# One fused attention and expert kernel: Wk ahead on ScalarE's DMA queue, two more warm-up products, bias rows summed sooner, ScalarE's order in slot 11, and a small store one slot later

## The chip, the cores and the metric

The kernel runs on one core of one Trainium2 chip. The metric is the device time of one execution in microseconds, as the median of the runs shown. Matrix products run on TensorE (PE; its weight loads are listed as PEld), elementwise work on VectorE (DVE), ScalarE (ACT) and GpSimd (POOL). DMA transfers are issued by SyncE (SP) and by ScalarE, each from a queue of its own that is served in order.

## What is computed

The inputs are 2048 rows `x` and 2048 rows of context, 1024 wide, in 16 blocks of 128 rows. All of it is float32.

```python
def attend(text, features):                 # text = layernorm(x), features = ctx
    Q = text @ Wq + bq
    K = features @ Wk + bk
    attn = softmax(Q @ K.T / sqrt(1024))    # within a block of 128 rows
    return attn @ features
x = x + tanh(g_xattn) * attend(layernorm(x), ctx)
def experts(h):                             # 64 experts of rank 8, 16 chosen by a router
    scores = (h @ router_w.T) @ keys.T
    gate = softmax over the 16 largest scores, 0 elsewhere
    return ((h @ A.T) * gate) @ B.T * 2
x = x + tanh(g_ffn) * experts(layernorm(x))
```

## The kernel before

Each operand of a large product is split into a high part (rounded, written by ScalarE) and a low part (the remainder, written by VectorE or GpSimd); one product becomes three, high by high, high by low and low by high. Waits are written out by hand with semaphores, and every engine works through one fixed list of instructions, so an instruction that waits holds up everything behind it on its engine. The same holds for the DMAs on SP's queue and on ScalarE's.

**Front.** Ten products of a tile of ones (`L1479`) run first, as warm-up. Eight narrow products of the router's two factors follow (`L1483`, result in bank 7 of PSUM, from where VectorE copies it to `r_rows`, `L1086`).

**Stage one** (`L1512`) multiplies Wk by the row-centred Wq into M. It has two halves of eight steps k; a step takes 128 rows of Wk and of Wq and issues 24 products of 128x512. For each k SP loads Wq's rows (`L336`, two buffers), ScalarE sums them (`L713`), VectorE makes the mean (`L1074`), ScalarE writes Wk's and Wq's high parts (`L692`, `L722`), GpSimd Wk's low part (`L566`) and VectorE Wq's (`L1081`). Beside that VectorE accumulates two bias rows: `add_to_v` (`L1066`, `L1068`) adds Wk's rows times bq to `v_bc`, and `L1087`, `L1089` add Wq's rows times bk to `acc_u`. The first of these needs the small constants `small`, the last DMA on ScalarE's queue. SP loads Wq's rows for k = 2 only when VectorE has done Wq's low parts and `acc_u` of k = 0. The first part of Wk is on ScalarE's queue too, behind the router's factors `rw` and `kt`.

**Stage two** (`L1544`) is 14 slots (two times seven, a Strassen scheme) of four chunks of twelve products, M times the context's transpose. Chunk k of a slot reads `ring[k]`, whose high part ScalarE writes and whose low part VectorE writes for the next slot as soon as the slot before has used it (`split_right`). In slot 0, after chunk 0, `biases` sums the columns of u (`L1557`), and after chunk 2 `bias_rows` sums v over the partitions (`L1566`); ScalarE then copies the rows back to `v_bc` (in `copy`, `L692`), and its next work, `ring[1]` of slot 1, stands behind that copy. VectorE takes the results out of PSUM (`L1170` to `L1202`) and forms the dot products of the context rows with v (`c_column`, `L1206`).

**Slot 11** holds the first softmax. `scores(0)` (`L1585`) runs after chunk 1; then ScalarE adds the bias to c (`take_cb`), VectorE makes the logits (`softmax_head`), ScalarE the exponentials (`exp`), PE the transposed probabilities (`L1600`, after chunk 3), and both split them (`split_pt`). In the same slot ScalarE splits the experts' left factor `art_raw` into `art` (`split_art`), eight pieces of 128x576: 512 columns from A and 64 that belong to the router and come out of `r_scratch`; it waits for both kinds of load together:

```python
                if s == 11:
                    act.wait_ge(art_in, 64)
                    act.wait_ge(c_done, 15)
                    split_art(range(4))
```

SP loads the context rows of the first attended block, `load_cn(0, 0)`, only when the ring's last chunk of slot 12 has been split (`ring_lo`), because they share memory. In slot 13, after chunk 0, PE attends (`attend`, `L1609`); it waits there for VectorE's results of slot 12 (`L1195`). All of c, 16 rows of 128, is stored to `c_scratch` by SP in slot 11 (`L489`) and read back in pairs of rows (`load_cb`, `L398`) from slot 13 on.

**Stage three** is a loop over eight pairs of blocks: scores, softmax, attention, the second layernorm, the experts' first product (`L1630`), top-16 gate, and the second product (`L1649`, again seven Strassen products). `experts_in` of pair 0 waits for GpSimd's low parts of `art` (`ar_lo`).

## Time and profile before

| | us |
|---|---|
| median of 3 runs | 519.36 |
| lowest and highest run | 518.82, 520.19 |
| the profiled execution's own time | 518.56 |
| its span (first to last instruction) | 516.8 |
| PE busy in the span | 507.0 |
| VectorE, ScalarE, GpSimd busy | 344.5, 271.2, 264.0 |

The span is what the views are measured in; it starts at the first instruction, and 1.8 us of the execution's time lie outside it. Busy times are sums over the span and PE's ends are modelled, so its 98 per cent says that it seldom waits, and not that it runs at its peak.

### The profile page before, as it was taken

What the parts mean: (1) busy time and instruction counts of PE and PEld (TensorE: products, weight loads), DVE (VectorE), ACT (ScalarE), POOL (GpSimd) and SP (SyncE); (2) the same over time, 40 slices, a digit from 0 to 9 for tenths busy, and PEclk for the clock granted to TensorE, in tenths of its full rate; (3) what the DMA queues carried; (4) which work ended last, traced back from release to release, by engine and by line L of the source; (5) the groups of instructions that cost most, each with busy time, mean ns of one, the idle gap of its engine ahead of it and who ended that gap; (6) DMA issues with size and microseconds to landing.
All of it is one profiled execution on the core that took longest, in us unless ns stands there. A gap on an engine that the chain in (4) does not pass through costs nothing.

```text
span 516.8 us, 7763 instructions
## 1 busy us (share of the span) xinstructions
PE 507.0 (98%) x2799; PEld 444.3 (86%) x2799; DVE 344.5 (67%) x749; ACT 271.2 (52%) x500; POOL 264.0 (51%) x211
## 2 busy tenths in 40 slices
PE   8999999999999999999799999999999999999997
PEld 7888888887888888887689998999989899998986
DVE  4788637269999757987856855473654646545683
ACT  4664768646665446536564744445445354553420
POOL 2222447319587000049747574929659294783900
PEclk7999999999999999999999999999999999999999
DMA  5888780022276979797899541734719156230103
GB/s 168 275 259 299 271 306 0 0 82 82 82 238 201 313 282 344 254 309 270 298 345 332 177 149 41 261 131 148 256 62 304 74 169 231 84 120 22 61 22 143
DMA packets 52246, 96.47 MB, mean 187 GB/s; under 512 B 5200, under 2 KB 24928, under 8 KB 52080
## 3 DMA queue, kind: packets, MB, share of 16 engines
q1 hardware_dynamic: 50416, 90.39, 51.0%
q10 hardware_dynamic: 1792, 5.58, 3.3%
q8 instruction: 22, 0.36, 0.3%
q14 instruction: 16, 0.13, 0.1%
HBM read 76.82 MB, written 19.14 MB: 186 GB/s over the span
## 4 chain that ended last, share of the span: by engine, by line
PE 67%; DVE 18%; DMA 7%; issue 3%; ACT 3%; SPq 1%; ACTq 0%; DVEq 0%
PE ps L1630 19%; PE ps L1512 17%; PE ps L1649 13%; DVE ring L1036 6%; PE ps L1585 4%; PE ps L1609 4%; PE ps L1544 3%; PE ps L1618 2%; PE ps L1766 2%; DMA g_scratch<-a 2%; DVE cbuf L1206 2%; DVE a L1036 2%; DMA art_raw<-r_scratch 2%; DMA xbuf<-in_x 1%; PE ps L1638 1%
## 5 line engine op out<-in xcount | busy, mean ns | idle before, releaser
L1544 PE MATMUL ps<-ring,lhs 128*128 128x512 f32 x672 | 154.5, 390 | 1.0 <-DVE ring L1036 0.7
L1544 PEld LDWEIGHTS ps<-ring,lhs 128*128 128x128 f32 x672 | 125.7, 188 | 28.2 <-DVE ring L1036 1.1
L1630 PE MATMUL ps<-art,xnt 128*128 128x288 f32 x768 | 107.1, 297 | 0.5 <-DVE xnt L1036 0.4
L1630 PEld LDWEIGHTS ps<-art,xnt 128*128 128x128 f32 x768 | 103.3, 189 | 1.7 <-DVE xnt L1036 0.6
L1512 PE MATMUL ps<-wq,wk 128*128 128x512 f32 x384 | 90.1, 398 | 1.6 <-ACT wq L722 1.6
L1512 PEld LDWEIGHTS ps<-wq,wk 128*128 128x128 f32 x384 | 74.0, 193 | 17.4 <-ACT wk L692 1.7
L1649 PE MATMUL ps<-bt,zs 128*128 128x512 f32 x294 | 69.5, 390 | 0.0
L1649 PEld LDWEIGHTS ps<-bt,zs 128*128 128x128 f32 x294 | 54.6, 188 | 11.0
L566 POOL TENSOR_TENSOR lhs<-lraw,lhs 128x512 fp32r<-128x512 f32 x24 | 41.4, 1753 | 29.2 <-DVE lraw L1036 19.7
L1036 DVE TENSOR_TENSOR ring<-bq,ring 128x512 fp32r<-128x512 f32 x40 | 44.2, 1133 | 14.4 <-ACT ring L692 14.4
L566 POOL TENSOR_TENSOR wk<-wk_raw,wk 128x512 fp32r<-128x512 f32 x16 | 25.6, 1600 | 50.1 <-ACT wk L692 50.1
L566 POOL TENSOR_TENSOR cn<-cn_raw,cn 128x512 fp32r<-128x512 f32 x32 | 40.8, 1307 | 12.5 <-ACT cn L692 12.5
L566 POOL TENSOR_TENSOR a<-a,a 128x512 f32<-128x512 f32 x8 | 12.4, 1578 | 60.4 <-DVE a L1036 60.4
L692 ACT ACTIVATE ring<-bq 128x512 fp32r<-128x512 f32 x40 | 24.5, 626 | 32.1 <-PE ps L1544 31.8
L1036 DVE TENSOR_TENSOR xs<-ps,xs 128x512 f32<-128x512 f32 (+3 forms) x28 | 20.2, 726 | 24.7 <-POOL xs L566 14.8
L566 POOL TENSOR_TENSOR o_e<-o_u,o_e 128x512 f32<-128x512 f32 x6 | 7.7, 1286 | 50.0 <-DVE o_u L1036 50.0
L1238 DVE SCALAR_TENSOR_TENSOR xs<-ps,att_scale,xs 128x1024 f32<-128x1024 f32 x16 | 20.5, 1284 | 15.0 <-PE ps L1609 15.0
L1585 PE MATMUL ps<-gb,xt 128*128 128x128 f32 x256 | 30.0, 275 | 0.0
L692 ACT ACTIVATE xnt<-ps 128x512 fp32r<-128x512 f32 x32 | 17.4, 596 | 23.7 <-PE ps L1618 23.6
L1585 PEld LDWEIGHTS ps<-gb,xt 128*128 128x128 f32 x256 | 29.4, 192 | 0.1
L836 ACT ACTIVATE xn<-xs,x_mean 128x1024 f32<-128x1024 f32 x16 | 18.5, 1153 | 19.3 <-DVE x_mean L1241 19.3
L847 ACT ACTIVATE xn<-xs,x_shift,rs 128x1024 f32<-128x1024 f32 x15 | 18.6, 1242 | 17.6 <-DVE x_shift L1036 17.6
(160 smaller groups left out, 768.5 us busy)
## 6 DMA issues: line engine op xcount, KB each, us to landing
bq<-in_ctx_t SPq DMA_DIRECT2D x8, 1024.0 KB, 9.4
g_scratch<-a SPq DMA_DIRECT2D x8, 1024.0 KB, 8.2
xt<-in_x_t SPq DMA_DIRECT2D x8, 1024.0 KB, 7.1
gb<-g_scratch SPq DMA_DIRECT2D x8, 1024.0 KB, 9.2
xs<-in_x SPq DMA_DIRECT2D x16, 512.0 KB, 4.4
cn_raw<-in_ctx SPq DMA_DIRECT2D x16, 512.0 KB, 5.9
out_x<-xs SPq DMA_DIRECT2D x31, 256.0 KB, 2.0
xbuf<-in_x ACTq DMA_DIRECT2D x10, 512.0 KB, 3.9
```

Source lines behind the costliest of these rows:

```text
L566: return nc.gpsimd.tensor_tensor(out_, a, b, op)
L692: nc.scalar.activation(out_, in_, ACT.Copy).then_inc(sem_, 1)
L836: nc.scalar.activation(xn[:], x_of(p, i), ACT.Square, bias=x_mean[:, i:i + 1], accum_out=x_var[:, i:i + 1]).then_inc(sq_done, 1)
L847: nc.scalar.activation(xn_of(p, i)[:], x_of(p, i), ACT.Identity, bias=x_shift[:, i:i + 1], scale=rs2[:, i:i + 1]).then_inc(xn_set, 1)
L1036: return nc.vector.tensor_tensor(out_, a, b, op)
L1238: nc.vector.scalar_tensor_tensor(xj, ps[:, b:b + 2, :], att_scale[:, 1, i:i + 1], xj, ALU.mult, ALU.add, accum_out=x_sum[:, i:i + 1]).then ...
L1512: last = nc.tensor.matmul(ps[:, b, :], wk[:, n % 3, a, j * P:(j + 1) * P], wq[:, c, k, h * H2:(h + 1) * H2], start=(k == 0 and q == 0), st ...
L1544: last = nc.tensor.matmul(ps[:, s % 2 * 4 + b, :], lhs[m][:, a, k, b * P:(b + 1) * P], ring[:, k, c, :], start=(k == 0 and q == 0), stop=( ...
L1585: last = nc.tensor.matmul(ps[:, b, cols], xt[:, k, cols], gb[:, k, cols], start=(k == 0), stop=(k == KD - 1))
L1609: last = nc.tensor.matmul(ps[:, b + h, :], pt[:, a, i, :], c_t[:, c, h * H2:(h + 1) * H2], start=(q == 0), stop=(q == 2))
L1630: last = nc.tensor.matmul(ps[:, 2 * i + h, 0:ZC], xnt[i][:, a, k, :], art[:, c, k, h, :], start=(n < 2), stop=(n >= 46))
L1649: last = nc.tensor.matmul(ps[:, b, :], zs[:, Z_OF[m], a, k, :], bt[m][:, c, k, :], start=(k == 0 and q == 0), stop=(k == 1 and q == 2))
```

## The change

Five edits are made together.

1. On ScalarE's queue the first part of Wk is issued first, then `rw`, then `small`; `kt` moves to SP's queue, behind the two loads of Wq for k = 0. PE runs twelve warm-up products instead of ten. VectorE's `add_to_v(0)`, with its wait for `small`, moves behind Wq's low parts of k = 0.
2. `bias_rows` runs right behind `biases`, before chunk 1 of slot 0.
3. `split_art` copies A's 512 columns alone and waits for A's two loads alone; the router's columns of all eight pieces are copied in one instruction at the end of slot 11 behind a semaphore of their own (`ra_in`), and GpSimd's low parts are split the same way, so that PE waits for nine of them and not eight.
4. In slot 11 ScalarE's order after `take_cb` was: pieces 4 and 5, `exp`, c's bias, `ring[2]`, `split_pt`, pieces 6 and 7. It becomes: c's bias, piece 4, `ring[2]`, `exp`, `split_pt`, pieces 5 to 7, the router's columns.
5. SP stores c to `c_scratch` in slot 13, behind that slot's store of results, and not in slot 11.

```diff
--- before.py
+++ after.py
@@ -217,7 +217,8 @@
 
         gb_in, xt_in = sem("gb_in"), sems("xt_in", 2)
         cn_in, xs_in = sems("cn_in", 2), sems("xs_in", 2)
-        art_in, r_done, r_set, ar_hi, ar_lo = (sem(n) for n in ("art_in", "r_done", "r_set", "ar_hi", "ar_lo"))
+        art_in, ra_in, r_done, r_set, ar_hi, ar_lo = (
+            sem(n) for n in ("art_in", "ra_in", "r_done", "r_set", "ar_hi", "ar_lo"))
         ct_done, ct_set, spill_st, cb_in = (sem(n) for n in ("ct_done", "ct_set", "spill_st", "cb_in"))
         bt_in, bt_hi, bt_lo = sems("bt_in", 7), sem("bt_hi"), sem("bt_lo")
         sc_done, cb_set, max_done, exp_done, pt_done, pt_hi, pt_lo = (
@@ -337,6 +338,8 @@
                         .then_inc(wq_in[k % 2][h], 16)
                 if k > 0:
                     load_wk(k)
+                else:
+                    sp.dma_start(kt[:], keys_t).then_inc(rk_in, 16)
                 if k == 2:
                     sp.wait_ge(r_set, 1)
                     sp.dma_start(r_d, r_rows[:].rearrange("p k h e -> p (k h e)")).then_inc(spill_st, 16)
@@ -475,7 +478,7 @@
                     sp.wait_ge(spill_st, 16)
                     for h in range(2):
                         sp.dma_start(art_raw[:, :, h, NB // 2:ZC],
-                                     r_d.rearrange("p (k h e) -> p k h e", k=KD, h=2)[:, :, h, :]).then_inc(art_in, 16)
+                                     r_d.rearrange("p (k h e) -> p k h e", k=KD, h=2)[:, :, h, :]).then_inc(ra_in, 16)
                     sp.wait_ge(ring_lo, 4 * (7 + P5) + 4)
                     load_xt(1)
                 if s == 11:
@@ -485,9 +488,9 @@
                     sp.wait_ge(sc_done, 1)
                     load_cn(0, 1)
                     load_gb(1)
+                if s == 13:
                     sp.wait_ge(ct_set, 1)
                     sp.dma_start(c_d, ct[:]).then_inc(spill_st, 16)
-                if s == 13:
                     sp.wait_ge(sl_done, Q4 * 13)
                     load_bt(P5)
                     load_bt(P4)
@@ -616,7 +619,11 @@
 
             for k in range(KD):
                 pool.wait_ge(ar_hi, k + 1)
-                tt(art[:, 1, k, :, :], art_raw[:, k, :, :], f(art[:, 0, k, :, :]), ALU.subtract).then_inc(ar_lo, 1)
+                tt(art[:, 1, k, :, 0:NB // 2], art_raw[:, k, :, 0:NB // 2], f(art[:, 0, k, :, 0:NB // 2]),
+                   ALU.subtract).then_inc(ar_lo, 1)
+            pool.wait_ge(ar_hi, KD + 1)
+            tt(art[:, 1, :, :, NB // 2:ZC], art_raw[:, :, :, NB // 2:ZC], f(art[:, 0, :, :, NB // 2:ZC]),
+               ALU.subtract).then_inc(ar_lo, 1)
             split_cn(0, 1)
             split_cn(0, 0)
 
@@ -691,9 +698,8 @@
             def copy(out_, in_, sem_):
                 nc.scalar.activation(out_, in_, ACT.Copy).then_inc(sem_, 1)
 
+            act.dma_start(wk_raw[:, 0, :], wk_d[0:P, 0:H2]).then_inc(wk_in[0], 16)
             act.dma_start(rw[:], router_w).then_inc(rk_in, 16)
-            act.dma_start(kt[:], keys_t).then_inc(rk_in, 16)
-            act.dma_start(wk_raw[:, 0, :], wk_d[0:P, 0:H2]).then_inc(wk_in[0], 16)
             act.dma_start(small[:], smalls).then_inc(const_in, 16)
 
             def split_wk(n):
@@ -858,7 +864,7 @@
 
             def split_art(ks):
                 for k in ks:
-                    copy(art[:, 0, k, :, :], art_raw[:, k, :, :], ar_hi)
+                    copy(art[:, 0, k, :, 0:NB // 2], art_raw[:, k, :, 0:NB // 2], ar_hi)
 
             for s in range(NS):
                 pr, m = divmod(s, 7)
@@ -877,7 +883,7 @@
                 if s + 1 < NS:
                     split_right(s + 1, 0)
                 if s == 11:
-                    act.wait_ge(art_in, 64)
+                    act.wait_ge(art_in, 32)
                     act.wait_ge(c_done, 15)
                     split_art(range(4))
                 if s == 12:
@@ -910,18 +916,22 @@
                     split_cn(0, 0)
                 if s == 11:
                     take_cb()
-                    split_art(range(4, 6))
-                    exp(0)
                     act.wait_ge(ct_done, 1)
                     nc.scalar.activation(ct[:], ps[0:NT, 1, 0:P], ACT.Identity, bias=uk[0:NT, KD:KD + 1])\
                         .then_inc(ct_set, 1)
-                if s + 1 < NS:
+                    split_art(range(4, 5))
+                    split_right(12, 2)
+                    exp(0)
+                if s + 1 < NS and s != 11:
                     split_right(s + 1, 2)
                 if s < NT - XEARLY:
                     load_x(XEARLY + s)
                 if s == 11:
                     split_pt(0)
-                    split_art(range(6, KD))
+                    split_art(range(5, KD))
+
+                    act.wait_ge(ra_in, 32)
+                    copy(art[:, 0, :, :, NB // 2:ZC], art_raw[:, :, :, NB // 2:ZC], ar_hi)
 
             def split_bt(m):
                 act.wait_ge(bt_in[m], 16)
@@ -1073,8 +1083,8 @@
                 dve.wait_ge(sum_done, 2 * k + 2)
                 nc.vector.tensor_scalar(neg_mean_w[:, k:k + 1], row_sum_w[:, k, 0:1], row_sum_w[:, k, 1:2], -1.0 / D,
                                         ALU.add, ALU.mult).then_inc(mean_done, 1)
-                dve.wait_ge(const_in, 16)
-                add_to_v(k)
+                if k > 0:
+                    add_to_v(k)
                 for h in range(2):
                     dve.wait_ge(wq_hi, 2 * k + h + 1)
                     cols = slice(h * H2, (h + 1) * H2)
@@ -1082,6 +1092,8 @@
                                                    f(wq[:, 0, k, cols]), ALU.add, ALU.subtract).then_inc(wq_lo, 1)
 
                 if k == 0:
+                    dve.wait_ge(const_in, 16)
+                    add_to_v(k)
                     dve.wait_ge(r_done, 1)
                     nc.vector.tensor_copy(r_rows[:].rearrange("p k h e -> p (k h e)"), ps[:, 7, :]).then_inc(r_set, 1)
                     nc.vector.tensor_scalar(acc_u[:], raw, bk_c[:, 0:1], None, ALU.mult).then_inc(u_acc, 1)
@@ -1475,7 +1487,7 @@
         @block.tensor
         def _(pe):
             pe.wait_ge(ones_set, 1)
-            for _ in range(10):
+            for _ in range(12):
                 nc.tensor.matmul(ps[:, 6, 0:P], ones[:], ones[:], start=True, stop=True)
 
             pe.wait_ge(rk_in, 32)
@@ -1653,10 +1665,9 @@
 
             slot_chunk(0, 0)
             biases()
+            bias_rows()
             for k in range(1, Q4):
                 slot_chunk(0, k)
-                if k == 2:
-                    bias_rows()
             for s in range(1, NS):
                 for k in range(Q4):
                     slot_chunk(s, k)
@@ -1682,7 +1693,7 @@
             for p in range(NPAIR - 1):
                 q = p - 1
                 if p == 0:
-                    pe.wait_ge(ar_lo, KD)
+                    pe.wait_ge(ar_lo, KD + 1)
                 experts_in(p, 0, range(0, 8))
                 if p == 1:
                     transpose_z(0, 0)
```

## Rows read from the trace of the kernel before

**Rows 1.** Waits of PE: engine, line, who released it; total us, times, longest.

```profile
PE ps L1609 <- DVE a L1195: 2.7, 1, 2.7
PE ps L1512 <- ACT wq L722: 1.6, 1, 1.6
...
PE ps L1544 <- DVE ring L1036: 0.7, 1, 0.7
...
PE ps L1544 <- DVE pt L1036: 0.4, 1, 0.4
```

**Rows 2.** Chain that ended last, 0 to 99 us: start, us, what.

```profile
1.65 5.34 DMA wk_raw<-in_wk
...
7.65 0.62 ACT wq L722
...
8.41 90.07 PE ps L1512 x384
```

**Rows 3.** Timeline, 0 to 26 us: start, us, engine, line, instruction.

```profile
0.74 0.42 ACTq L694 DMA_DIRECT2D rw<-in_router_w  x1
...
0.99 3.94 PE L1479 MATMUL ps<-ones 128*128 128x128 f32 x20 [0.99 <-POOL ones L568]
...
4.86 1.99 PE L1483 MATMUL ps<-kt,rw 16*128 16x64 f32 x16
...
5.38 0.21 DVE L1074 TENSOR_SCALAR neg_mean_w<-row_sum_w 128x1 f32<-128x1 f32 x1 [5.38 <-ACT sum_junk L713]
...
7.69 1.60 DVE L1066 TENSOR_SCALAR v_bc<-wk_raw,small 128x512 f32<-128x512 f32 x1 [2.09 <-DMA small<-in_smalls]
...
9.21 1.40 DVE L1081 SCALAR_TENSOR_TENSOR wq<-wq_raw,neg_mean_w,wq 128x512 fp32r<-128x512 f32 x2
...
11.14 1.39 DVE L1087 TENSOR_SCALAR acc_u<-wq_raw,small 128x1024 f32<-128x1024 f32 x1
...
12.62 0.80 SPq L336 DMA_DIRECT2D wq_raw<-in_wq  x2
...
18.35 1.29 POOL L566 TENSOR_TENSOR wk<-wk_raw,wk 128x512 fp32r<-128x512 f32 x1 [6.37 <-ACT wk L692]
```

**Rows 4.** Windows of PE in the front: busy (instructions), granted clock, DMA.

```profile
6.90:8.40 1.50, 0.00 (x0) 0.68 0.92 369
8.40:14.20 5.80, 5.79 (x14) 0.50 0.10 37
```

**Rows 5.** Timeline, 97 to 126 us.

```profile
109.62 1.03 ACT L692 ACTIVATE v_bc<-ps 128x1024 f32<-128x1024 f32 x1 [6.30 <-PE ps L1566]
...
111.19 0.69 DVE L1036 TENSOR_TENSOR ring<-a,ring 128x512 fp32r<-128x512 f32 x1 [4.67 <-ACT ring L692]
...
124.75 1.77 DVE L1036 TENSOR_TENSOR ring<-bq,ring 128x512 fp32r<-128x512 f32 x1
```

**Rows 6.** Chain that ended last, 228 to 262 us.

```profile
223.07 7.75 DMA art_raw<-r_scratch
...
240.95 1.89 DVE ring L1036
...
242.86 5.65 DMA cn_raw<-in_ctx
```

**Rows 7.** Timeline, 213 to 300 us, and SP alone, 230 to 272 us.

```profile
230.85 2.41 ACT L692 ACTIVATE art<-art_raw 128x576 fp32r<-128x576 f32 x4 [5.16 <-DMA art_raw<-r_scratch]
...
247.47 8.75 SPq L374 DMA_DIRECT2D g_scratch<-a  x2
...
257.96 1.10 SPq L398 DMA_DIRECT2D c_bc<-c_scratch  x1
...
260.37 1.21 SPq L389 DMA_DIRECT2D cn_raw<-in_ctx  x2
...
269.62 1.06 ACT L692 ACTIVATE cn<-cn_raw 128x1024 fp32r<-128x1024 f32 x1 [0.20 <-DMA cn_raw<-in_ctx]
```

**Rows 8.** Tile g_scratch, 240 to 270 us, its three stores.

```profile
DMA to landing us min/median/max: 5.2/6.9/10.1
```

## The prediction

> **What bounds the kernel now.** I read the waits of PE first: an edit that shortens a wait of another engine counts only where PE's own time moves. Apart from start and end, PE waits in four places that the change comes near [rows 1]: 1.6 us ahead of the first product of stage one, 0.7 in slot 2 for the ring, 0.4 in slot 12 for the split probabilities, and 2.7 ahead of the first attention. Everywhere else PE has its next product at hand, and the time is PE's work and its clock.
>
> The chain of the front comes second. It goes from Wk's first load, issued at 1.65 and landed 5.34 later, over ScalarE's copies to the first product at 8.41, and from there through 384 products without a break [rows 2]. The windows then show what that start costs beyond the 1.6 us: PE idles from 6.85 to 8.41 behind the router's products [rows 3], the granted clock falls in that stretch to a mean of 0.68, and it is 0.50 (1.2 GHz) until 14.2, in which 14 products take 5.8 us [rows 4]. The other 370 take 90.07 - 5.8 = 84.3 us [rows 2, 4], 0.228 each, at 2.4 GHz. So 14 products took 2.6 us more than they would have.
>
> Last I read the chain around slot 11. Its links before the 2.7 us wait are no products: the router's load, VectorE's split of the ring's last chunk, then the context load that this split releases [rows 6].
>
> **The front (edit 1).** When can the first product start? Two paths.
>
> PE's own: ten warm-up products took 3.94 us and ended at 4.9 [rows 3]. Two more cost 0.45 (if the last ones run at the higher clock, at about 0.22 each) to 0.79 (two of the mean 0.394). The router's eight take 1.99 us [rows 3], so PE is free at 7.3 to 7.65.
>
> The data: Wk is issued at the time that `rw` was, 0.74 instead of 1.65 [rows 2, 3]. If it still needs 5.34 us it lands at 6.1, 0.91 earlier, and the first product is due at 7.5. If it comes sooner it shares the engines with Wq's loads: its 256 KB at 369 GB/s [rows 4] are 0.7 us, by which the sums of Wq, and the mean that stood at 5.6 [rows 3], come later; then the first product is due about 7.0 to 7.4. I take 7.45, between both paths, a gain of 0.95.
>
> The Trainium skill ("DMA: Bandwidth & Descriptors", Rules for kernel authors) says that spreading transfers over queues buys no bandwidth and saves only the time of issue. By that rule the whole gain at the start is 0.91, against my 0.95.
>
> With no gap behind the router's products I expect the clock to hold: minus 2.6. Start and clock make 3.55. But PE can only be as early as the data of the next steps. In the kernel before, step 0 ends at 14.2 + 10 x 0.228 = 16.5, step 1 at 21.95, and step 2 needs Wk's low part, ready at 18.35 + 1.29 = 19.64 [rows 3]: a margin of 2.3. That data comes from loads which SP issues at 12.62, when VectorE has done `acc_u` of step 0 at 12.53 [rows 3]. VectorE's list between 7.69 and 12.53 is 4.84 us of work with no pause, begun by a wait for `small` of 2.09. Moving `add_to_v(0)` lets VectorE begin with Wq's low parts, at the first copy of Wq, about 7.2. The list is the same but for overlap with GpSimd: `L1066` took 1.60 beside GpSimd's split, and it is the pair of `L1081` (1.40) that would now stand beside it; I take 4.6 us. `acc_u` then ends at 11.8, 0.7 earlier (bounds 0.4, if the list stays 4.84 and starts at 7.3, to 1.2, if it starts at 6.9 and shrinks to 4.4). So step 2 can start 2.3 + 0.7 = 3.0 us earlier than now, less than 3.55. **Front: -3.0** (bounds -0.95, if all products of that stretch run at 1.2 GHz again, to -3.55).
>
> `kt` on SP costs that queue about 0.4 us of issue ahead of Wq's second loads, which ScalarE sums only behind its copies of step 0 [rows 2]; without that cover 0.4 would fall on step 1. For the steps behind step 2 I charge nothing: PE has no wait there now [rows 1], and their loads hang on VectorE's and GpSimd's work of the steps before, which moves along.
>
> **The bias rows (edit 2).** The four products are moved, not removed: zero for PE. What moves is ScalarE's copy of v: it waited 6.30 us, to 109.62, with `ring[1]` of slot 1 behind it [rows 5]. Now it runs two chunks earlier, 24 x 0.228 = 5.5 us; `ring[1]` then waits for chunk 1 alone, one chunk (2.7) and the copy's 1.03 sooner, and VectorE's list of slot 1 (the sum for P3, three splits, then the operands of slot 3) can begin some 3.7 us sooner. But ScalarE's next ring chunks wait for PE, so only about 1 us of that reaches the late split at 124.75, which holds PE by 0.7 [rows 1, 5]. Against it: GpSimd's left splits, which need that sum, start as much earlier, and a split on VectorE takes 1.77 beside GpSimd and 0.69 alone [rows 5]. Bounds: 0.7, and 0.2 if the slower splits eat two thirds. **-0.6.**
>
> The Trainium skill ("GPSIMD Engine Reference", Specifications) says why: GpSimd shares its SBUF interfaces with VectorE's instructions of two SBUF inputs. By that rule two of slot 1's splits grow by 1.08 each, and the wait would go by 0.2 rather than 0.6.
>
> **Slot 11 (edits 3 and 4).** ScalarE waits 5.16 us, to 230.85, for the router's load alone [rows 6, 7]; A's loads were issued ahead of it. With the wait on A, pieces 0 to 3 and `ring[1]` are done before the scores end, so c's bias and VectorE's logits follow the scores directly, some 2.5 us earlier. That gain dies at PE: `ring[2]` now stands ahead of `exp` and needs chunk 2 of slot 11, and the transposed probabilities stand behind chunk 3. What is left there is the 0.4 us wait and the small pause ahead of the transposes.
>
> Behind it stands the 2.7 us wait. Its chain starts at VectorE's last ring split of slot 12, 240.95 + 1.89, which lets SP load the context, 5.65 us [rows 6]. VectorE reaches that split about 1.5 us sooner, but now ScalarE is late for it: behind `split_pt` come pieces 5 to 7 and the router's columns, four copies of about 0.55 (four of 576 columns took 2.41 [rows 7]), where there were two. I put VectorE's split at 240.6 and its end at 0.5 us earlier. Bounds: 1.4 earlier if GpSimd is quiet and the split takes 0.69; 0.2 later if ScalarE comes at 241.2. PE's own 0.4 is earned only as a longer wait for attention. **-0.5.**
>
> **c's store (edit 5).** SP's store moves behind the results' store that is issued just ahead of 256.2 [rows 7], and the read of c waits for its landing. It lands behind that store, in 5.2 to 10.1 us [rows 8]: 261.4 to 266.3. Queued behind this wait on SP: c's read (now 257.96), two loads of x, two context loads (now 260.37), the last Strassen store and a load of B. The first of those context rows is the tightest: ScalarE waited 0.20 us for it at 269.62 [rows 7], so it took 9.2 from issue, while the one of [rows 6] took 5.65; 3.6 us of it were queue. At 5.2, SP is 3.5 late, and the queue covers it. **+0.2** (bounds 0 and 4.8).
>
> **Sum.** -3.0 - 0.6 - 0.5 + 0.2 = -3.9. The profiled execution, 518.56 us, would become 514.7. It lies 0.8 under the median of the three runs, 519.36, so I forecast 515.5 for the median.
>
> **The rivals.**
> *The clock falls again.* The router's narrow products might count for little, so that the clock drops once more in the first steps. For it: now it fell soon after them [rows 4]. Against: the gap that followed them is gone. If half of the stretch is slow, the front gives 0.95 + 1.3 = 2.25 and the time is 516.3; if all of it, 517.5.
> *The front does not move.* Twelve warm-ups at 1.2 GHz to the end and the router's products behind them would bring PE free only at 8.2 to 8.4, whatever Wk does, with the clock still to rise. Front -0.3, time 518.2: no change that counts.
> *Slot 11 gives more.* The last ring split comes 1.4 us early and the front its 3.55: 513.8.
> *c's store comes late (slower).* If it lands as the slowest of [rows 8], at 266.3, SP is 8.4 us late; the context load then needs its bare 5.65 from 268.8 and lands at 274.4, 4.8 later, and the second softmax with PE's transposes stands behind ScalarE's copy of it. -4.1 + 4.8: 520.1. It decides from 4.1 us of lateness on, a landing at 265.6; from 5.7 on the loss is over 0.3 per cent.
>
> **Chances.** A measurement of this kernel tells about 0.3 per cent, 1.56 us, from no change. The forecast, with own range 514.0 to 516.2: 0.54. Clock falls again: 0.25. Front does not move: 0.10. More: 0.06. Late store: 0.05. Faster is the first, nearly all of the second and the fourth: 0.84; same 0.13; slower 0.03 (the late store past its point). The range of 8 in 10 runs from 513.4, near the case with more, to 518.0, which takes in both cases of the clock and leaves out most of the unmoved front and of the late store.
>
> **What the profile would show.** Right: the wait of 1.6 us at `L1512` gone; first product of stage one at 7.2 to 7.6; granted clock 1.0 from there to 20 us; `acc_u` of step 0 ending near 11.8 and a small wait of PE (about 0.5) ahead of step 2; no PE wait in slots 2 and 12; a wait of about 2.7 still ahead of attention; the pair's context row landing within 0.3 of its old distance from attention. Wrong: a clock of 0.5 behind the router's products, a first product past 8, a PE wait at the second pair's transposes, or a context load in slot 12 issued later than before against PE's chunks.

## The result and the profile after

The changed kernel takes 515.38 us (median of 20 runs, 513.03 to 519.47), the kernel before 519.14 (20 runs, 514.91 to 521.13): ratio 0.9939, interval 0.9916 to 0.9962. The profiled execution took 514.6 us with a span of 512.8, against 518.56 and 516.8. The forecast was 515.5, from a sum of -3.9 us; the two profiled executions differ by 3.96. That agreement is luck, of errors that cancel: the front gave 0.8 instead of 3.0, slot 11 gave 2.1 instead of 0.5 and the bias rows 1.0 instead of 0.6.

Where the time went is read from the starts of PE's products, the same products in both traces (us):

| kernel | first of stage one | slot 0 | slot 3 | slot 11 | attention | second transposes | end |
|---|---|---|---|---|---|---|---|
| before | 8.41 | 98.32 | 134.87 | 222.13 | 254.57 | 275.19 | 516.77 |
| after | 8.88 | 97.49 | 133.07 | 220.11 | 250.44 | 271.19 | 512.79 |

The differences of the pieces: up to slot 0 -0.83, slots 0 to 2 -0.97, slots 3 to 10 -0.22, slot 11 to the first attention -2.11, from there to the transposes of the second pair's probabilities +0.13, the rest +0.02. They add up to -3.98.

The waits of PE after the change (engine, line, releaser; total, times, longest in us):

```profile
PE ps L1621 <- DVE a L1207: 1.2, 1, 1.2
PE ps L1491 <- POOL ones L571: 1.0, 1, 1.0
PE ps L1495 <- DMA kt<-in_keys_t: 0.9, 1, 0.9
PE ps L1642 <- DVE xnt L1046: 0.4, 1, 0.4
```

Against [rows 1], the waits in slots 2 and 12 are gone, attention's wait fell from 2.7 to 1.2, and the 1.6 ahead of stage one became 0.9 ahead of the router's products, for `kt`.

The front, in the timeline of 0 to 26 us (start, us, engine, line, instruction):

```profile
0.74 0.41 ACTq L701 DMA_DIRECT2D wk_raw<-in_wk  x1
0.99 4.89 PE L1491 MATMUL ps<-ones 128*128 128x128 f32 x24 [0.99 <-POOL ones L571]
...
1.65 0.42 SPq L342 DMA_DIRECT2D kt<-in_keys_t  x1
...
6.60 0.63 ACT L719 ACTIVATE sum_junk<-wq_raw 128x512 f32<-128x512 f32 x1 [0.56 <-DMA wq_raw<-in_wq]
6.81 2.14 PE L1495 MATMUL ps<-kt,rw 16*128 16x64 f32 x16 [0.92 <-DMA kt<-in_keys_t]
7.23 0.61 ACT L699 ACTIVATE wk<-wk_raw 128x512 fp32r<-128x512 f32 x1
7.36 0.21 DVE L1084 TENSOR_SCALAR neg_mean_w<-row_sum_w 128x1 f32<-128x1 f32 x1 [7.36 <-ACT sum_junk L719]
...
8.88 17.37 PE L1524 MATMUL ps<-wq,wk 128*128 128x512 f32 x69
...
11.32 1.40 DVE L1099 TENSOR_SCALAR acc_u<-wq_raw,small 128x1024 f32<-128x1024 f32 x1
...
12.81 0.80 SPq L337 DMA_DIRECT2D wq_raw<-in_wq  x2
```

Wk is issued first, but ScalarE copies it only at 7.23, with no wait of its own, behind the two sums of Wq that now end at 7.32. The mean stands at 7.36, where it stood at 5.38 [rows 3]. Wk lands 4.9 us after its issue, at 5.6 (7.0 before), and what ScalarE waits for is Wq, whose first two loads land at 5.3 and 6.6 where its sums began at 3.92 and 4.63 before. The router's products begin at 6.81 instead of 4.86. So the first product comes at 8.88, 0.47 later than before.

The windows of PE there (stretch; busy and instructions; granted clock; DMA):

```profile
8.50:12.00 3.50, 3.50 (x11) 0.51 0.10 40
12.00:20.00 8.00, 8.00 (x37) 1.00 0.73 228
```

The clock fell again, right behind the router's products, but only from 8.52 to 11.94 (before 7.45 to 14.28). From 8.88 to 11.94 at 1.2 GHz PE gets through about seven products, where it had 14 [rows 4]. Stage one takes 88.61 from its first product to slot 0, instead of 89.91.

Slot 0 in the timeline of 97 to 126 us, against [rows 5]:

```profile
103.34 1.03 ACT L699 ACTIVATE v_bc<-ps 128x1024 f32<-128x1024 f32 x1 [0.85 <-PE ps L1578]
...
106.73 0.69 DVE L1046 TENSOR_TENSOR ring<-a,ring 128x512 fp32r<-128x512 f32 x1 [1.04 <-ACT ring L699]
```

The copy of v comes 6.28 earlier, its wait fell from 6.30 to 0.85, and VectorE's split behind it comes 4.5 earlier; 0.83 of each is the front's.

The chain ahead of attention, 235 to 256 us (start, us, what):

```profile
239.36 0.74 DVE a L1194
...
244.71 2.24 DVE ring L1046 x2
...
247.79 1.28 DVE ring L1046 x2
249.07 1.33 DVE a L1207 x2
250.44 3.02 PE ps L1621 x12
```

The context load that stood in this chain [rows 6] is no longer in it: it is VectorE's list alone, eight results from 239.36 on, four ring splits, two more results. The same stretch and what follows in the timeline:

```profile
226.80 2.19 ACT L699 ACTIVATE art<-art_raw 128x512 fp32r<-128x512 f32 x4 [3.13 <-DMA art_raw<-in_a_t]
...
238.43 1.00 DVE L1046 TENSOR_TENSOR ring<-bq,ring 128x512 fp32r<-128x512 f32 x1 [0.79 <-ACT ring L699]
...
239.46 0.33 SPq L392 DMA_DIRECT2D cn_raw<-in_ctx  x1
...
242.92 1.07 ACT L699 ACTIVATE cn<-cn_raw 128x1024 fp32r<-128x1024 f32 x1 [1.48 <-DMA cn_raw<-in_ctx]
...
252.14 0.50 SPq L493 DMA_DIRECT2D c_scratch<-ct  x1
...
257.45 0.34 SPq L401 DMA_DIRECT2D c_bc<-c_scratch  x1
...
266.19 1.06 ACT L699 ACTIVATE cn<-cn_raw 128x1024 fp32r<-128x1024 f32 x1 [0.93 <-DMA cn_raw<-in_ctx]
```

Counted from the start of slot 11, ScalarE's first copies of A stand at 6.7 (8.7 before), VectorE's last ring split of slot 12 at 18.3 (18.8) and its end at 19.3 (20.7), since it took 1.00 instead of 1.89. The context is there 3.5 us after its issue, instead of 5.65. Counted from attention, c is read at 7.0 instead of 3.4, and ScalarE waits 0.93 for the context row at 266.19, where it waited 0.20 [rows 7].

### The profile page after: what moved, and what is told of

The parts are those of the page before. It is cut to its first block, busy times and chain, and to the rows that moved or that the text cites. A ratio compares the mean times of both kernels' runs of the same rounds, so it can differ in the third digit from the quotient of the medians.

```text
span 512.8 us, 7773 instructions
## 1 busy us (share of the span) xinstructions
PE 506.3 (99%) x2803; PEld 444.7 (87%) x2803; DVE 338.0 (66%) x749; ACT 271.6 (53%) x501; POOL 262.0 (51%) x212
## 4 chain that ended last, share of the span: by engine, by line
PE 92%; DVE 4%; DMA 1%; ACT 1%; issue 1%; SPq 0%; DVEq 0%; ACTq 0%
PE ps L1556 27%; PE ps L1642 19%; PE ps L1524 17%; PE ps L1661 13%; PE ps L1597 5%; PE ps L1621 4%; PE ps L1630 2%; PE ps L1777 2%; PE ps L1650 1%; DMA kt<-in_keys_t 1%; DVE ring L1046 1%; DVE a L1194 1%; DVE a L1200 1%; DVE xs L1250 1%; ACT art L699 0%
## 5 line engine op out<-in xcount | busy, mean ns | idle before, releaser
L1524 PE MATMUL ps<-wq,wk 128*128 128x512 f32 x384 | 88.8, 394 | 0.0
L569 POOL TENSOR_TENSOR lhs<-lraw,lhs 128x512 fp32r<-128x512 f32 x24 | 38.8, 1653 | 29.9 <-DVE lraw L1046 16.1
L1046 DVE TENSOR_TENSOR ring<-bq,ring 128x512 fp32r<-128x512 f32 x40 | 39.8, 1025 | 13.7 <-ACT ring L699 13.6
L569 POOL TENSOR_TENSOR cn<-cn_raw,cn 128x512 fp32r<-128x512 f32 x32 | 40.8, 1307 | 10.2 <-ACT cn L699 10.2
L1046 DVE TENSOR_TENSOR xs<-ps,xs 128x512 f32<-128x512 f32 (+3 forms) x28 | 20.2, 726 | 24.8 <-POOL xs L569 14.8
L842 ACT ACTIVATE xn<-xs,x_mean 128x1024 f32<-128x1024 f32 x16 | 18.5, 1154 | 18.1 <-DVE x_mean L1253 18.1
```

The lines of the kernel that those rows point to most:

```text
L569: return nc.gpsimd.tensor_tensor(out_, a, b, op)
L842: nc.scalar.activation(xn[:], x_of(p, i), ACT.Square, bias=x_mean[:, i:i + 1], accum_out=x_var[:, i:i + 1]).then_inc(sq_done, 1)
L1046: return nc.vector.tensor_tensor(out_, a, b, op)
L1524: last = nc.tensor.matmul(ps[:, b, :], wk[:, n % 3, a, j * P:(j + 1) * P], wq[:, c, k, h * H2:(h + 1) * H2], start=(k == 0 and q == 0), st ...
```

## The experiments

Each is an edit of the changed kernel. Every kernel has one trace, so a piece of a trace is compared below with the same piece in all kernels that share its code. The times are medians; the ratio is to the kernel before, in runs that alternate with it. "Attention" is its start counted from the start of slot 11.

### One part undone at a time

Edit 1 undone (queue order, `kt`, ten warm-ups, `add_to_v` early):

```
...
-            act.dma_start(wk_raw[:, 0, :], wk_d[0:P, 0:H2]).then_inc(wk_in[0], 16)
             act.dma_start(rw[:], router_w).then_inc(rk_in, 16)
+            act.dma_start(kt[:], keys_t).then_inc(rk_in, 16)
+            act.dma_start(wk_raw[:, 0, :], wk_d[0:P, 0:H2]).then_inc(wk_in[0], 16)
...
-            for _ in range(12):
+            for _ in range(10):
```

> The changed kernel with edit 1 undone (ScalarE's queue as before with rw, kt, Wk, small; ten warm-up products; add_to_v(0) ahead of Wq's low parts); edits 2 to 5 stay. Theory A, read from the two traces: edit 1 brought the first product 0.5 us later and not earlier, and what stage one gained, 0.8 us, is the clock alone. Then this kernel lies about 0.8 us above the changed one, some 3.2 us under the kernel before, with its first product at 8.4 and PE's waits after 100 us as in the changed kernel. Rival, the prediction's sizes: the front is worth 3.0 us, and this kernel is only about 0.9 us faster than the one before.

515.99 us (12 runs; before 518.88), ratio 0.9952 [0.993, 0.9975]. Slot 0 starts at 98.63, 1.14 later than in the changed kernel; PE waits 1.9 ahead of stage one and the clock is low from 7.63 to 14.46, much as before. The first product comes at 8.87 and not at the expected 8.4, though this front is that of the kernel before: so the changed kernel's 8.88 is not shown to be later than the old order's. All of edit 1 is worth about 1 us, a third of the 3.0.

Edit 2 undone:

```
-            bias_rows()
             for k in range(1, Q4):
                 slot_chunk(0, k)
+                if k == 2:
+                    bias_rows()
```

> The changed kernel with edit 2 undone (bias rows after chunk 2 of slot 0). Theory A: the wait in slot 2 and the short pauses around it come back, and slot 3 begins 1.0 us later against the end of stage one than in the changed kernel. Rival, the prediction: 0.6 us. Rival two: with the other edits in place the late copy of v costs nothing, and slot 3 begins where it does in the changed kernel.

517.24 us (12), 0.9971 [0.9948, 0.9994]. The wait of 0.7 for the ring is back, and slots 0 to 2 take 36.55 us as in the kernel before, against 35.58 in every kernel with the edit. It is worth 0.97 there, more than the 0.6 of the sum: the whole wait and the short pauses around it. This trace also has a wait of 0.8 for the second pair's probabilities (attention to second transposes 21.59 instead of 20.75); its chain goes over c's store, issued at 252.6 and 6.01 in landing.

Edits 3 and 4 undone (A and the router's columns awaited together, split in one; ScalarE's old order):

```
-                    act.wait_ge(art_in, 32)
+                    act.wait_ge(art_in, 64)
...
-                    split_art(range(4, 5))
-                    split_right(12, 2)
-                    exp(0)
+                    split_art(range(4, 6))
+                    exp(0)
```

> The changed kernel with edits 3 and 4 undone (art's pieces with the router's columns in them, one wait for all four loads, ScalarE's old order in slot 11). Theory A: attention begins about 2.1 us later against the start of slot 11 than in the changed kernel, since the last ring split of slot 12 comes late again and the context load behind it takes over 5 us. Rival, the prediction: 0.5 us, with most of the rest a longer wait of PE ahead of attention in both.

517.63 us (12), 0.9966 [0.9936, 0.9996]. Attention at 32.04 (32.44 before, 30.33 after): the part is worth 1.7 in the trace. VectorE's first result stands at 240.58 instead of 239.36, or, from the start of slot 11, at 20.2 instead of 19.25. That is 0.95 of the 1.7; the rest is in the four ring splits behind it, 5.20 us here and 4.44 after the change, and they take 5.52 in a kernel that keeps these edits. PE waits 2.3 for attention, and behind that wait the clock falls from 252.48 to 255.9, which the changed kernel's profile doesn't show: attention to second transposes takes 22.20 instead of 20.75.

Edit 4 alone undone (order as before, A still awaited alone):

```
-                    act.wait_ge(ct_done, 1)
-                    nc.scalar.activation(ct[:], ps[0:NT, 1, 0:P], ACT.Identity, bias=uk[0:NT, KD:KD + 1])\
-                        .then_inc(ct_set, 1)
-                    split_art(range(4, 5))
-                    split_right(12, 2)
-                    exp(0)
+                    split_art(range(4, 6))
+                    exp(0)
+                    act.wait_ge(ct_done, 1)
...
```

> The changed kernel with ScalarE's old order in slot 11 (pieces 4 and 5, exp, c's bias, ring chunk 2, split_pt, pieces 6 and 7, then the router's columns), with the wait for A's loads alone kept: edit 3 without edit 4. Theory A: almost all of slot 11's 2.1 us is the removed wait for the router's load; attention begins within 0.4 us of the changed kernel's, 30.0 to 30.7 us after slot 11's start. Rival: the order is what counts (ring chunk 2 ahead of exp, VectorE's splits earlier), and attention comes 31.5 us or more after slot 11's start.

515.22 us (12), 0.9945 [0.9922, 0.9968]. Attention at 29.75. In its timeline:

```profile
227.46 2.19 ACT L699 ACTIVATE art<-art_raw 128x512 fp32r<-128x512 f32 x4 [3.66 <-DMA art_raw<-in_a_t]
...
238.05 0.69 DVE L1045 TENSOR_TENSOR ring<-bq,ring 128x512 fp32r<-128x512 f32 x1 [1.16 <-ACT ring L699]
```

The last ring split of slot 12 ends at 238.74, 18.5 from the start of slot 11, with the old order of ScalarE. That is 0.8 earlier than the 19.3 of the changed kernel, and the same 19.3 stands in all eleven traces with the new order, which puts one more copy of A ahead of ScalarE's part of this split. So the wait on A alone gives all that was gained there; at this split the new order loses 0.8, and in the times it gives nothing that these runs can tell.

Edit 5 undone (c stored in slot 12):

```
+                    sp.wait_ge(ct_set, 1)
+                    sp.dma_start(c_d, ct[:]).then_inc(spill_st, 16)
                 if s == 13:
-                    sp.wait_ge(ct_set, 1)
-                    sp.dma_start(c_d, ct[:]).then_inc(spill_st, 16)
```

> The changed kernel with edit 5 undone (c stored by SP in slot 11). Theory A: the context load of slot 12 is issued by SP at the same place, since that wait is longer than the store; ScalarE's wait of 0.93 us for the context row of the second pair falls back to about 0.2, and PE's second transposes of probabilities come about 0.1 us earlier against attention: 0.1 us faster than the changed kernel, which the times can't tell. Rival: the store in slot 11 delays the context load (it lands in 3.5 us in the changed kernel and took 5.65 before), so that attention comes 1 to 2 us later.

514.29 us (12), 0.9941 [0.9912, 0.9971]. Attention at 29.49, second transposes 20.65 behind it, 0.1 less than after the change. But the kernels with edit 1 and with edit 4 undone keep the later store and have 20.62 and 20.65, so this 0.1 is not shown to be the store's; the times can't tell the two kernels apart. Two lines of this trace bear on slot 11 (below):

```profile
241.88 2.56 POOL L569 TENSOR_TENSOR cn<-cn_raw,cn 128x512 fp32r<-128x512 f32 x2
...
244.71 1.88 DVE L1046 TENSOR_TENSOR ring<-bq,ring 128x512 fp32r<-128x512 f32 x3
```

### What in edit 1 works

The DMA order of the kernel before, with twelve warm-ups and the moved `add_to_v`:

```
...
-            act.dma_start(wk_raw[:, 0, :], wk_d[0:P, 0:H2]).then_inc(wk_in[0], 16)
             act.dma_start(rw[:], router_w).then_inc(rk_in, 16)
+            act.dma_start(kt[:], keys_t).then_inc(rk_in, 16)
+            act.dma_start(wk_raw[:, 0, :], wk_d[0:P, 0:H2]).then_inc(wk_in[0], 16)
```

> The changed kernel with the DMA queues of the front as before (ScalarE: rw, kt, Wk, small; nothing of kt on SP); twelve warm-up products and the moved add_to_v(0) stay. Theory A: kt behind Wq's loads on SP, and Wk beside Wq's loads, are what makes the router's products start at 6.8 instead of 4.9 and Wq's sums end at 7.3 instead of 5.3. Undone, the router's products follow the warm-up at about 5.7, Wq's sums end near 5.3 again, and Wk's landing (about 7.0) sets the first product at 8.4 or earlier: about 0.4 us earlier than in the changed kernel, and acc_u of step 0 earlier than 12.5. Rival: the front's loads land about 0.5 us apart from one execution to the next whatever the order, and the first product comes at 8.4 to 8.9 in all orders.

514.62 us (11; before 518.59), 0.9932 [0.9908, 0.9955]. The front in its timeline, and a window of PE:

```profile
5.27 0.21 DVE L1083 TENSOR_SCALAR neg_mean_w<-row_sum_w 128x1 f32<-128x1 f32 x1 [5.27 <-ACT sum_junk L718]
...
6.38 1.99 PE L1494 MATMUL ps<-kt,rw 16*128 16x64 f32 x16
...
7.24 0.63 ACT L697 ACTIVATE wk<-wk_raw 128x512 fp32r<-128x512 f32 x1 [2.00 <-DMA wk_raw<-in_wk]
...
8.62 16.63 PE L1523 MATMUL ps<-wq,wk 128*128 128x512 f32 x65 [0.25 <-ACT wq L727]
...
9.75:13.10 3.35, 3.35 (x10) 0.50 0.00 0
```

The mean is back at 5.27, and ScalarE waits 2.00 for Wk, but it copies Wk at 7.24 either way (7.23 after the change). The new order of the loads only exchanged which of the two is late; slot 0 starts at 97.39 with the old order, at 97.49 with the new. Over all traces with twelve warm-ups ahead of the router's products it starts at 97.34 to 98.28 with the old order (four kernels) and at 97.49 to 97.76 with the new (five). PE pauses only 0.25 ahead of stage one here, and the clock falls all the same. The Trainium skill ("DMA: Bandwidth & Descriptors", Rules for kernel authors) says that spreading transfers over queues buys no bandwidth. The two traces agree: Wk issued first lands at 5.6 instead of 7.2, and ScalarE's second sum of Wq begins at 6.60 instead of 4.53.

Ten warm-ups with the rest of the change:

```
-            for _ in range(12):
+            for _ in range(10):
```

> The changed kernel with ten warm-up products instead of twelve. Theory A: PE then idles longer ahead of the router's products (from 4.9 to about 6.8), so the clock is not up ahead of stage one's products or falls for longer; the first product stays at 8.8 to 8.9, stage one takes about 89.8 us as before instead of 88.6 to 88.8, and the kernel is about 1 us slower than the changed one. Rival: two warm-up products change nothing; the length of the slow stretch differs from one execution to the next for other reasons, and the times are those of the changed kernel.

517.43 us (12), 0.9977 [0.9958, 0.9996]. From its timeline:

```profile
6.64 3.67 PE L1495 MATMUL ps<-kt,rw 16*128 16x64 f32 x16 [1.02 <-DMA kt<-in_keys_t]
...
10.24 14.96 PE L1524 MATMUL ps<-wq,wk 128*128 128x512 f32 x57
```

Two windows of PE (as above):

```profile
10.24:14.00 3.76, 3.76 (x10) 1.00 0.06 16
14.10:20.00 5.90, 5.90 (x27) 1.00 0.95 295
```

The router's products take 3.67 instead of the 1.99 of [rows 3], and the first product comes at 10.24, not at the expected 8.8 to 8.9. Ten products of stage one take the 3.76 us up to 14.0, the next 27 take 5.90: 0.38 each, then 0.22. The granted clock is printed as 1.00 in both windows, but the pace of the first is that of the 0.50 of [rows 4], 0.41 a product; so in this front the pace tells the level, and the printed clock doesn't. Slot 0 starts at 99.16, 1.67 later than with twelve. So the two added products, which the sum took for a cost, are what carries the front here; with `kt` late and only ten, the pace stays low through the router's products. They don't carry it in every execution: with Wk copied at 8.16 a kernel with twelve started slot 0 at 98.28, as late as the kernel before. That the moved `add_to_v` does nothing for PE was not tried alone.

A front without a fall of the clock: 26 warm-ups, and the router's products behind the first seven of stage one:

```
+                        if n == 0 and i == 7:
+                            router()
...
-            for _ in range(12):
+            for _ in range(26):
```

> The changed kernel with 26 warm-up products, and the router's eight products moved behind the first seven products of stage one (bank 7 is needed only by the last three of step 0). Nothing narrow and no gap then stands between the warm-up and stage one. Theory A: the slow clock of the first products comes from the router's narrow products and the gap, so here the granted clock stays at full level from the warm-up on, stage one takes 89.9 - 14 x 0.2 = 87.1 us, plus 2.0 us for the router inside it and minus the 0.1 of pause, and the first product stands at 8.9 or earlier: stage one ends at 97.5 to 98.0, that is no gain in the end of stage one against 97.5 but without the slow stretch. If Wq's and Wk's copies allow it the first product comes earlier by the router's 2 us less its wait (8.1 to 8.3): a gain of 0.6. Rival: the clock falls all the same (the wait for step 2's data, at about 20), and stage one ends 1.5 us later.

518.41 us (12), 1.0003 [0.9985, 1.0022]. From its timeline:

```profile
9.44 1.86 PE L1527 MATMUL ps<-wq,wk 128*128 128x512 f32 x7
...
11.23 1.99 PE L1496 MATMUL ps<-kt,rw 16*128 16x64 f32 x16
13.16 12.12 PE L1527 MATMUL ps<-wq,wk 128*128 128x512 f32 x49
13.26 0.69 DVE L1098 COPY r_rows<-ps 128x512 f32<-128x512 f32 x1 [2.40 <-PE ps L1496]
```

The clock held, by the pace too: 377 products take 86.46 from 13.16 on. Two things changed together, the warm-up and the router's place, so this kernel doesn't tell which of them holds it. And still slot 0 starts at 99.46, 1.97 later than after the change. The account: the first product 9.44, the router's products inside of stage one 1.99, 384 products at the 0.228 of [rows 2, 4] 87.5; the 0.5 left is a wait ahead of step 2. VectorE's copy of the router's rows waited 2.40 for PE, so the loads of step 2 were issued at 14.71 (12.81 after the change), and two starts of PE's products at 22.9 and 23.4 lie 0.5 apart. The same account for the changed kernel is 8.88 + 87.5 + 1.1 for the slow products. What this kernel saves in clock it pays for the later first product and for the router's products, which lie in front of the data there and hide. The trace also has a pause of 0.86 at the start of slot 8 that no part of the edit explains (0.33 at the same place in the kernel with the lowest median below), and a wait of 2.3 ahead of attention with a fall of the clock behind it.

Nine warm-ups, each router product followed by a warm-up product, three more behind (with the old DMA order and edit 5 undone):

```
...
                 last = nc.tensor.matmul(ps[:, 7, c * NE:(c + 1) * NE], rw[:, c * P:(c + 1) * P], kt[:],
                                         start=True, stop=True)
+                if c < KD - 1:
+                    nc.tensor.matmul(ps[:, 6, 0:P], ones[:], ones[:], start=True, stop=True)
...
```

> The kernel without the new DMA order and later store (first of this set), with the router's eight products mixed one by one with warm-up products (nine ahead, seven between, three behind) in place of twelve ahead. Theory: the clock falls in the first products because eight narrow products and a gap stand together; mixed with wide ones and with no gap up to the first product at about 8.6, the clock stays up, the seven slow products become fast, and stage one takes 87.3 us instead of 88.8: 1.4 us faster, unless the data of step 2 (at 20.3) takes 0.5 of it back. Rival: the clock falls as before, or the products behind the router's push the first product past 9, and it is not faster.

522.84 us (9; before 518.34), 1.009 [1.0058, 1.0121]: 0.9 per cent slower. From its timeline:

```profile
5.13 0.69 PE L1494 MATMUL ps<-kt,rw 16*128 16x64 f32 x2
...
5.75 0.80 PE L1497 MATMUL ps<-ones 128*128 128x128 f32 x2
...
16.43 8.93 PE L1527 MATMUL ps<-wq,wk 128*128 128x512 f32 x30
```

A pair of the two kinds takes 1.34 us (5.13 to 6.47). Unmixed and at the low pace, a router's product took 0.46 (eight in 3.67 with ten warm-ups) and a warm-up product 0.47 (nine in 4.21 here), 0.93 together: alternating adds 0.4 to a pair. The first product of stage one comes at 16.43, and the first 11 of them still take 3.67. The granted clock is printed as 1.00 there too, against that pace. The theory that mixing keeps the clock up failed.

### Can more be had?

Edit 5 and the DMA order of edit 1 undone together, the rest kept:

```
-                else:
-                    sp.dma_start(kt[:], keys_t).then_inc(rk_in, 16)
...
+                    sp.wait_ge(ct_set, 1)
+                    sp.dma_start(c_d, ct[:]).then_inc(spill_st, 16)
                 if s == 13:
...
+            act.dma_start(kt[:], keys_t).then_inc(rk_in, 16)
+            act.dma_start(wk_raw[:, 0, :], wk_d[0:P, 0:H2]).then_inc(wk_in[0], 16)
```

> Edits 2, 3 and 4, twelve warm-up products and the moved add_to_v(0), without the new DMA order of the front and without the later store of c: only what the earlier kernels showed to help. Expected: first product at about 8.6, one slow stretch of the clock in the first products, slot 3 at 133.0, attention 29.5 to 31.4 us after slot 11's start, second transposes 20.6 after attention; 514.3 us, 4.6 under the kernel before and 0 to 1 under the changed kernel. Rival: the new order of the front is needed, and this comes out at 515.5 or more.

513.89 us (12; before 518.34), 0.9924 [0.9901, 0.9948], the lowest median. Its interval overlaps the changed kernel's, so it is not shown to be faster. Attention at 29.46, with a wait of 0.6.

The same with attention one chunk later in slot 13:

```
-                    if s == 13 and k == 0:
+                    if s == 13 and k == 1:
```

> The kernel above with attention of the first pair after chunk 1 of slot 13 instead of after chunk 0. The wait of PE ahead of attention (0.7 to 2.3 us) should go, and with it the fall of the clock that some executions show right behind it (3.4 us at half speed, 1.6 us lost). Theory: most of it comes back as a wait ahead of the transposes of xn, since the layernorm behind attention is then 1.5 us later; net 0 to -0.7, but no fall of the clock at 252. Rival: the layernorm has room, and the kernel is faster by the whole wait, 0.7 to 2.3.

514.22 us (11), 0.9932 [0.991, 0.9954]. The wait ahead of attention is gone, and there is a new one:

```profile
PE ps L1629 <- ACT xn L852: 1.5, 1, 1.5
```

It stands ahead of the transposes of the rows that attention's result is normalized into. The chain from attention over VectorE and ScalarE to them is the bound, not PE's place in it.

And with the scores of the second pair ahead of these transposes:

```
-            transpose_xn(0, 0)
             scores(1)
+            transpose_xn(0, 0)
             transpose_xn(0, 1)
```

> The kernel above, and the second pair's scores ahead of the first transposes of xn instead of behind them, so that the layernorm has 3.6 us more. Theory: no wait ahead of attention nor ahead of the transposes; a new wait of about 1 us behind the second transposes, for ScalarE's and VectorE's splits of xn; net -0.5 to -1 against the kernel with attention after chunk 0. Rival: the scores wait for VectorE's last results of slot 13 for a time as long as what is saved, net 0 or slower.

516.7 us (12), 0.9974 [0.9949, 0.9998]: the wait was not filled but split into three, 1.9 for `xn`, 0.8 for the scores' operand and 0.4 for the probabilities.

## Why the sum came out and which steps failed

**First product at 7.45: wrong, 8.88.** This is the first step that failed. Three of its terms did. Wk landed at 5.6, earlier than the 6.1 of the step, but 0.7 was allowed for what it takes from Wq's loads; the mean came 1.98 later, and ScalarE, which sums Wq ahead of copying Wk, turned that into a copy at 7.23. `kt` on SP was charged to SP's queue alone; it went behind Wq's first two loads, and the router's products waited for it until 6.81. And the two added warm-up products, priced at 0.45 to 0.79, took 0.95 (twelve in 4.89, ten in 3.94); in six other traces twelve took 5.46 to 5.49, which is the low pace to the end of the warm-up, as the rival "the front does not move" had it.

**The clock holds, -2.6: wrong.** The rival "the clock falls again" came true. Its half-slow case is what the rows show: seven products instead of 14, worth 1.30 in stage one, of which the later first product takes 0.47 back. That leaves the front's -0.83, against -3.0 predicted and -2.25 in the rival. The 0.47 is between these two traces alone, as the old order gives first products from 8.41 to 9.54. The reason given for the step, no gap behind the router's products, is refuted: they ended at 8.95 by the modelled ends, with the first product at 8.88, and the granted clock is 0.51 from there on; with the old DMA order, where PE pauses 0.25 in all, it fell too. What the runs show in its place is the number of warm-ups: with twelve ahead of the router's products stage one takes 88.5 to 88.8 in all nine traces, with or without a wait for `kt` and with Wk copied anywhere from 7.2 to 8.2; with ten and the old order it takes 89.8 and 89.9. When the clock falls within the front (between 8.1 and 10.2 in the nine) stays open.

**`acc_u` of step 0 ends at 11.8, and step 2 caps the gain: wrong and not reached.** It ended at 12.72, 0.19 later than before. Nothing of the moved `add_to_v` reached PE, as PE was never early enough to wait for step 2. The size of the cap was not tested: with the clock held PE did wait 0.5 there, but the loads of step 2 were issued 1.9 later in that kernel.

**The bias rows, -0.6: right, but past its bound of 0.7.** -0.97 measured, and 0.97 again with the edit undone. The feared slower splits beside GpSimd ate nothing of it: the wait went whole, and the two late splits of slot 1 took 1.01 and 1.25 beside GpSimd.

**Slot 11, -0.5: right place, size wrong by a factor of four.** 2.1 in the profiled execution, 1.7 against the kernel with edits 3 and 4 undone. The mis-sized term is the end of VectorE's last ring split of slot 12, taken as 0.5 earlier; it came 1.4 earlier, the bound of that term (20.7 to 19.3 on the clock of slot 11). Its start was right, and so was ScalarE as what holds it: 240.6 is 18.5 on that clock, it started at 18.3, and VectorE waited 0.79 for ScalarE. What failed is its length, 1.00 where the sum has some 1.7.

Behind it the context load also shortened, from 5.65 to 3.5, and dropped out of the chain. That is not the edits' doing: with edits 3 and 4 undone it took 3.4, and with edit 3 in place from 3.3 to 5.3. Nor is a short load the better one. In ten traces with edit 3 and attention after chunk 0 (all but one of them with VectorE's first result 19.2 from slot 11's start), attention lies at 29.5 to 31.4. Where the context took 4.4 to 4.5 it is at 29.5, where it took 3.3 to 3.5 it is at 30.3 to 31.4. With the short load GpSimd's splits of the context run on without a pause (5.51 us from 241.80 after the change, 2.56 and then a gap with edit 5 undone), and VectorE's first two ring splits beside them took 1.5 and 1.8 us instead of 0.7 each. So 1.0 to 1.4 of the gain is the edits', by VectorE's first result (20.2 and 20.6 without edit 3), and the rest is a draw of this trace; the two traces without edit 3 have attention at 32.0 and 32.4, behind all ten.

The second pair of ring splits ahead of attention varies as well: it takes 1.28 here and 2.38 in the kernel with the old DMA order, which has the same code in this slot. In its chain:

```profile
239.25 0.74 DVE a L1193
...
247.67 2.38 DVE ring L1045 x2
250.04 1.33 DVE a L1206 x2
251.42 4.61 PE ps L1620 x12
```

GpSimd begins B's splits at 248.12 there, in the first half of the pair, and at 248.45 after the change, when by the half of 1.28 the second split had just begun. The Trainium skill ("GPSIMD Engine Reference", Specifications) says that GpSimd shares its SBUF interfaces with VectorE. The 2.38 agrees with it; the 1.28 says that a GpSimd instruction which begins behind the split did not lengthen it here. That this is the whole difference was not tried.

**c's store, +0.2: not shown.** +0.13 behind attention, but two other traces with the later store have 0.00 and 0.03 there; the load that was 0.20 late is 0.93 late, and PE sees almost none of it. The slower rival, a late landing, did not come about in this profile; its mechanism shows once, in the trace with edit 2 undone, where PE waited 0.8.

**The wait for attention stays at 2.7: wrong,** it fell to 1.2, and in other kernels with the same edit it lies between 0.6 and 2.3.

## What to carry to other kernels

A load that is issued earlier is worth only what the next engine's order lets through: ahead of pricing a queue change, list what the reading engine does before it and whose loads share the transfer. A wait on two loads where the first use needs one of them is worth undoing, and its price is read from the whole list behind it, on the engine that ends last, not from the wait alone. And an agreeing total is no evidence for the steps; here the pieces between fixed products showed errors of 2.2 and 1.6 us, of opposite sign. A piece of one trace is itself a draw: attention lies 2 us apart between kernels that share the code ahead of it, so a gain is read from the step that repeats.

## What the runs showed of the hardware

The granted clock falls in the middle of the kernel too. Five of the fourteen profiles show it behind the wait ahead of attention, always after a wait of PE of 1.9 to 2.3 us, and attention to second transposes then takes 22.1 to 22.3 us instead of 20.6 to 20.8: some 1.5 us on top of the wait. In the kernel with the old DMA order the windows read:

```profile
252.10:255.40 3.30, 3.30 (x10) 0.50 0.61 230
255.50:260.00 4.50, 4.50 (x22) 1.00 1.07 324
```

The changed kernel, with a wait of 1.2, shows no such fall; but the kernel before, with 2.7, and the one with edit 1 undone, with 1.8, don't either, so the length of the wait alone doesn't decide it. It also goes with part of the spread between runs of one kernel: of the changed kernel's 20, the four with a mean clock of 0.989 to 0.990 took 518.7 to 519.5 us, the twelve from 0.996 up 513.0 to 516.8.
